# Four layers of a graph network on one core: row maximum and exponentials reordered, and the last four tiles of the second attention step mixed in transposed pairs

## What was changed

In group 0 the row maximum of tile (2, 0) moves ahead of the small operations of `search`, where it stood behind them. On ScalarE the exponentials of (2, 0) move ahead of the second evaluation of group 1, those of (2, 1) behind all of it. In groups 1 and 2 the first `mixed` moves ahead of `evaluate`. In the last group of the second step all four tiles are turned in a row, over two halves of PSUM, two of them into the space of exponentials already used. Then two products of 256 columns, with xa as the weights, give the mixed rows already transposed; one copy replaces four scaled copies and four transposes, and the row sum is divided out on VectorE, behind U2. Two waits of the DMA queue follow.

```diff
         def turned_half(st, g, u):
-            return 0 if u % 2 and (g == NG - 2 or st == 0 and g == NG - 1) else N
+            return 0 if u % 2 and g >= NG - 2 else N
...
+        def turned_at(st, g, u):
+            if st and g == NG - 1 and u >= 2:
+                return e_at(st, g, u - 2)
+            return atT[:, (st * NB + g * GRP + u) % 2, :]
+        PAIR = 2 * P
...
# the DMA queue
-                    sp.wait_ge(sg("ax"), 2 * NB - 1 + at - 2 * GRP)
+                    sp.wait_ge(sg("ax"), 2 * NB - 2)
...
-                    sp.wait_ge(sg("xa_out"), 2 * NB)
+                    sp.wait_ge(sg("z_end"), 1)
...
# ScalarE, group 0
-                        evaluate_early(1, 1, 0)
                         exps(2, 0)
-                        evaluate_early(1, 1, 1)
-                        evaluate_early(1, 1, 2)
+                        for u in range(GRP):
+                            evaluate_early(1, 1, u)
                         exps(2, 1)
-                        evaluate_early(1, 1, 3)
                         continue
...
# ScalarE, groups 1 and 2
                     exps(g + 1, 2)
+                    mixed(g - 1, 0)
                     evaluate(g, EVALS - 1)
-                    mixed(g - 1, 0)
                     exps(g + 1, 3)
...
# ScalarE, end of the second step
-                    turned(NG - 1, 0)
-                    turned(NG - 1, 1)
-                    mixed(NG - 1, 0)
+                    for u in range(GRP):
+                        turned(NG - 1, u)
                     scaled(zb, zb, range(FRONT), "ln5", ACT.Identity)
-                    turned(NG - 1, 2)
-                    mixed(NG - 1, 1)
-                    turned(NG - 1, 3)
-                    mixed(NG - 1, 2)
+                    act.wait_ge(sg("ax"), 2 * NB)
+                    nc.scalar.activation(tail[:, DONE:N].rearrange("p (i c) -> p i c", i=2),
+                                         blocks(ps[:, N:N + 2 * CH], 2)[:, :, 0:PAIR],
+                                         ACT.Copy).then_inc(sg("x_end_out"), 1)
                     scaled(xb, pa, range(FRONT), "ln6", ACT.Relu)
-                    mixed(NG - 1, 3)
                     continue
...
-            copy(tail[:, DONE:N], ps[:, 0:CH], "x_end")
...
# TensorE
+                def mix_pair(i, both):
+                    pe.wait_ge(sg("at_out"), st * NB + NB - GRP + 3 + i)
+                    o = N + i * CH
+                    for j in range(NB):
+                        mm = nc.tensor.matmul(ps[:, o:o + PAIR], xa[:, j, :], both[:, :, j * P:(j + 1) * P],
+                                              start=(j == 0), stop=(j == NB - 1))
+                    mm.then_inc(sg("ax"), 2)
...
+                if st:
+                    for u in range(GRP):
+                        turn_a(NG - 1, u)
+                    mix_pair(0, atT)
+                    mix_pair(1, arena[:, 0:2 * N].rearrange("p (s n) -> p s n", s=2))
+                else:
...
-            for b in range(FRONT, NB):
-                mm = nc.tensor.transpose(ps[:, (b - FRONT) * P:(b - FRONT + 1) * P], pa[:, b, :], ident[:, :])
-            mm.then_inc(sg("x_end"), 1)
...
# VectorE, search
+                if g == 0:
+                    row_max(st, 2, 0)
                 ahead_too = g + 1 < NG
...
-                if g + 2 < NG:
+                if 0 < g < NG - 2:
                     row_max(st, g + 2, 0)
...
# VectorE, end
-            step(v.tensor_tensor(zb[:, end, :], zb[:, end, :], blocks(ps[:, 0:CH], 4), ALU.add))
+            for u in range(GRP):
+                v.scalar_tensor_tensor(out=zb[:, FRONT + u, :], in0=ps[:, u * P:(u + 1) * P],
+                                       scalar=asum[:, (NG - 1) % 2, u:u + 1], in1=zb[:, FRONT + u, :], op0=ALU.mult,
+                                       op1=ALU.add)
+            dve.drain()
```

More of the change, by code:

```diff
@@ L201, in turned_half @@
         def turned_half(st, g, u):
-            return 0 if u % 2 and (g == NG - 2 or st == 0 and g == NG - 1) else N
+            return 0 if u % 2 and g >= NG - 2 else N
         def mixed_at(st, g, u):
-            return (u % 2) * CH if st and g == NG - 1 else turned_half(st, g, u)
+            return turned_half(st, g, u)
+        def turned_at(st, g, u):
[3 more added lines that the diff above has]
+        PAIR = 2 * P
         flags, flagT = small(32), small(32)
@@ L542, in turned @@
                     act.wait_ge(sg("a_turned"), n + 1)
-                    if n >= 2:
+                    if n >= 2 and not (st and g == NG - 1 and u >= 2):
                         act.wait_ge(sg("ax"), n - 1)
                     o = turned_half(st, g, u)
-                    nc.scalar.activation(atT[:, n % 2, :], ps[:, o:o + N], ACT.Copy).then_inc(sg("at_out"), 1)
+                    nc.scalar.activation(turned_at(st, g, u), ps[:, o:o + N], ACT.Copy).then_inc(sg("at_out"), 1)
                 def mixed(g, u):
@@ L655, in _ @@
                     mixed(NG - 1, u)
[L656 to L659, removed]
-            copy(tail[:, DONE:N], ps[:, 0:CH], "x_end")
+                copy(tail[:, DONE:N], ps[:, 0:CH], "x_rest")
+                copy(qT[:, DONE:N], ps[:, N:N + CH], "q_rest")
+                copy(kT[:, DONE:N], ps[:, N + CH:N + 2 * CH], "k_rest")
             for c in range(3):
@@ L926, in turn_a @@
                     if st and g == NG - 1:
-                        if u:
-                            pe.wait_ge(sg("at_out"), n)
+                        if u >= 2:
+                            pe.wait_ge(sg("at_out"), n - 1)
                     elif g >= NG - 2 and u >= 2:
@@ L942, in mix_a @@
                     pe.wait_ge(sg("at_out"), n + 1)
-                    if st and g == NG - 1 and u >= 2:
-                        pe.wait_ge(sg("xa_out"), n - 1)
                     o = mixed_at(st, g, u)
@@ L1019, in _ @@
                     pe.wait_ge(sg("zxa2_out"), 1)
[L1020 to L1026, removed]
+                if st:
[4 more added lines that the diff above has]
+                else:
+                    turn_a(NG - 1, 0)
+                    for u in range(GRP):
+                        if u + 1 < GRP:
+                            turn_a(NG - 1, u + 1)
+                        mix_a(NG - 1, u)
+                    pe.wait_ge(sg("xa_out"), NB)
                     projections(NB - GRP, N - DONE, N, N + CH, "_rest")
-            for b in range(FRONT, NB):
-                mm = nc.tensor.transpose(ps[:, (b - FRONT) * P:(b - FRONT + 1) * P], pa[:, b, :], ident[:, :])
-            mm.then_inc(sg("x_end"), 1)
             for c in range(3):
```

## What the kernel has to compute

```python
def _top_p_attention(X, W1, W2, W3):
    q = X @ W1.T @ W2.T
    k = X @ W3.T
    probs = jax.nn.softmax(q @ k.T / TAU, axis=-1)
    idx = jnp.argsort(-probs, axis=-1)
    sp = jnp.take_along_axis(probs, idx, axis=-1)
    cs = jnp.cumsum(sp, axis=-1)
    keep_sorted = cs - sp < TOP_P
    mask = jnp.zeros(probs.shape, dtype=bool).at[rows, idx].set(keep_sorted)
    A = probs * mask
    return A / jnp.maximum(A.sum(-1, keepdims=True), 1e-12)

for n in range(STEPS):            # 2
    A = _top_p_attention(Xa, W1, W2, W3)
    Xf = R @ Xf
    Xa = A @ Xa
    Z = Z + Xf @ U1[n].T + Xa @ U2[n].T
# then: x + layer norm of (X + Z); layer norm, relu; x + weights @ (h @ W + B)
```

## The kernel as it stood

| what | value |
|---|---|
| median of 3 runs | 1283.2 us (1278.53 to 1286.95) |
| the profiled execution's own time | 1280.46 us |
| its span | 1278.3 us |
| granted TensorE clock, mean | 0.841 of full |
| TensorE busy with matmuls | 857.8 us (67%) |
| VectorE busy | 954.4 us (75%) |
| ScalarE busy | 637.8 us (50%) |
| chain that ended last | VectorE 46%, TensorE 27%, ScalarE 14%, issue 6%, DMA 3% |

### Profiler output for the unedited kernel

One profiled execution on the slowest core, in us unless ns is written; L12 is line 12 of the kernel. 1 busy time (PEld: TensorE's weight loads), 2 busy tenths in 40 slices (PEclk: granted clock), 3 DMA queues, 4 the chain that ended last, 5 costly groups with the idle time before them and its releaser, 6 DMA issues.

```text
span 1278.3 us, 11842 instructions
## 1 busy us (share of the span) xinstructions
PE 857.8 (67%) x3816; PEld 530.5 (42%) x3816; DVE 954.4 (75%) x2081; ACT 637.8 (50%) x728; POOL 40.0 (3%) x57
## 2 busy tenths in 40 slices
PE   3789767938998599976205756658521564765898
PEld 1233355415343344433003646646200353664743
DVE  6899997065768676577998989892798999989420
ACT  5500011024775576546477878723647687862610
POOL 0000000002810000000000000000000000000000
PEclk9989999976999699988557787889755788677899
DMA  8765100066011212120000000000000000120701
GB/s 321 309 248 201 56 0 34 0 273 254 1 66 66 82 79 87 66 113 19 0 0 1 1 1 1 1 1 5 0 1 0 1 1 1 67 99 34 291 5 33
DMA packets 18831, 90.08 MB, mean 70 GB/s; under 512 B 2544, under 2 KB 7888, under 8 KB 8400
## 3 DMA queue, kind: packets, MB, share of 16 engines
q1 hardware_dynamic: 18768, 89.34, 18.1%
HBM read 71.51 MB, written 17.83 MB: 70 GB/s over the span
## 4 chain that ended last, share of the span: by engine, by line
DVE 46%; PE 27%; ACT 14%; issue 6%; DMA 3%; DVEq 3%; SPq 0%; ACTq 0%
DVE matrix_parts L1476 5%; DVE matrix_parts L1594 5%; PE ps L881 4%; PE ps L1067 4%; DVE matrix_parts L1583 4%; ACT matrix_parts L566 3%; PE ps L690 3%; DVE matrix_parts L1373 3%; DVE s L1223 3%; ACT matrix_parts L564 3%; PE ps L947 3%; PE ps L916 2%; PE ps L937 2%; DVE matrix_parts L1227 2%; DVE matrix_parts L1691 2%
## 5 line engine op out<-in xcount | busy, mean ns | idle before, releaser
L916 PE MATMUL ps<-s 64*128 64x512 f32 x256 | 88.4, 826 | 157.3 <-ACT matrix_parts L537 114.2
L423 ACT ACTIVATE arena<-ps 128x512 f32<-128x512 f32 (+3 forms) x24 | 22.5, 952 | 188.2 <-PE ps L731 91.4
L564 ACT ACTIVATE matrix_parts<-matrix_parts 128x2048 f16<-128x2048 f32 x50 | 99.9, 1997 | 32.3 <-DVE matrix_parts L1650 18.9
L916 PEld LDWEIGHTS ps<-s 64*128 64x128 f32 x256 | 29.5, 247 | 202.3 <-ACT matrix_parts L537 130.3
L1373 DVE TENSOR_REDUCE matrix_parts<-ps 128x1 f32<-128x2048 f32 x32 | 73.1, 2288 | 48.0 <-PE ps L916 47.9
L937 PE MATMUL ps<-ident,matrix_parts 128*128 128x128 f32 x416 | 66.0, 328 | 56.9 <-DVE matrix_parts L1691 26.4
L690 PE MATMUL ps<-matrix_parts,s 128*128 (+1 forms) x372 | 87.9, 394 | 18.6 <-DVE matrix_parts L1227 13.7
L566 ACT ACTIVATE matrix_parts<-matrix_parts 128x2048 f16<-128x2048 f32 x50 | 99.4, 1989 | 0.0
L537 ACT ACTIVATE matrix_parts<-ps,matrix_parts 128x2048 f32<-128x2048 f32 x26 | 51.1, 1964 | 92.8 <-DVE matrix_parts L1373 85.5
L947 PE MATMUL ps<-pb,matrix_parts 128*128 128x128 f32 x512 | 76.6, 322 | 30.0 <-ACT matrix_parts L546 30.0
L947 PE MATMUL ps<-pa,matrix_parts 128*128 128x128 f32 x512 | 75.1, 318 | 30.0 <-ACT matrix_parts L546 30.0
(11 more groups left out here) (331 smaller groups left out, 1719.1 us busy)
## 6 DMA issues: line engine op xcount, KB each, us to landing
arena<-in_adj SPq DMA_DIRECT2D x26, 1024.0 KB, 4.9
matrix_parts<-in_adjT SPq DMA_DIRECT2D x16, 1024.0 KB, 7.2
matrix_parts<-layer_weights SPq DMA_DIRECT2D x16, 1024.0 KB, 4.8
layer_weights<-arena SPq DMA_DIRECT2D x12, 1024.0 KB, 3.8
layer_weights<-zb SPq DMA_DIRECT2D x4, 1024.0 KB, 3.8
zb<-in_adj SPq DMA_DIRECT2D x3, 1024.0 KB, 8.2
s<-in_adj SPq DMA_DIRECT2D x3, 1024.0 KB, 8.6
arena<-in_W SPq DMA_DIRECT2D x1, 1024.0 KB, 4.9
```

The costliest lines, as they stand in the source:

```text
L564: nc.scalar.activation(unread_relu, e, ACT.Relu, scale=-1.0, bias=t, accum_out=act_relu[:, u:u + 1]).then_inc(sg("act_sums"), 1)
L916: mm = nc.tensor.matmul(ps[:, o:o + CH], qT[rows, (g * GRP + u) * P:(g * GRP + u + 1) * P], kT[rows, c * CH:(c + 1) * CH], start=True, sto ...
```

## Expected

VectorE was taken to bound the hand-over from first to second group, idling for logits; 5.4 us there plus 5.4 at the end made 10.8 off 1283.2, so 1272.4 us, between 1264 and 1281.

## Measured

The kernel needs nearly the same time, 0.38% less.

The changed kernel takes 1278.50 us (median of 16 runs, 1276.80 to 1281.52) against 1283.76 before (median of 16 runs beside it, 1278.53 to 1286.95). The ratio is 0.9962, with a 95% interval of 0.9950 to 0.9974: 5.3 us faster by the medians, about half of the 10.8 that was forecast. The profiled execution took 1278.18 us, with a span of 1276.0.

A forecast was written before the change was run, and what follows sets the result against it.

The forecast's parts named there:

- 5.4 from the hand-over of group 0 to group 1: Group 0 to 1 in both attention steps: VectorE's waits of 3.65 and 4.00 us should go; 5.4 us booked in all.
- 5.4 from the end of the second step: End of the second step: 2.4 us from VectorE's wait for a root plus 3 us on the path to the messages.
- the 2.7 us booked for each hand-over: Each step's group 0 to 1: gain kept after the wait goes and the following tile's exponential runs behind all four evaluations.
- It had them come at 685 to 687 us: First step, next tile's logits: 16 us of ScalarE work from a candidate about 2 us later; VectorE there at about 685.2.
- 2.4 us for a root: At the end, VectorE waits 2.68 us for a root because the last mixes hold ScalarE; 2.4 us booked as gain.
- nothing stands in ScalarE's way before the root: At the end: with mixing in transposed pairs, none of it delays ScalarE before the root; supports the 2.4 us.
- The second term: Path to the messages at the end: four transposes, a copy and a queue of twelve more leave it; 3 us gained.
- Four transposes, a copy and the messages: Path from 1208.22 to 1215.23, 7.0 us before: one group of four, a copy and 3.25 us of messages need about 4.
- The way to a slower result that the prediction named: ScalarE, taking each first mix before the last evaluation, waits for whole half-clock mixes: 27.6 us, giving 1300; over 1% slower: 0.04.
- The estimate of 6.9 us for a transposed pair: TensorE's mixing at the end: 32 half-products of 256 columns at half of 433 ns, 6.9 us a pair, costing no less.

## Afterwards

### Why the prediction was right in its direction and too large

The prediction booked 10.8 us: 5.4 from the hand-over of group 0 to group 1 in the two attention steps, and 5.4 from the end of the second step. Measured were 5.3, which leaves the time in the slow part of the stated range of 1264 to 1281 us. **The main cause of the outcome is the end: changed alone, it took 1277.13 us against 1284.12 (ratio 0.9950, 0.9931 to 0.9969), as much as the whole change, while the hand-over alone took 1282.95 (0.9992, 0.9980 to 1.0004).**

Stretches of five profiles, from starts of rows in their timelines, in us. "Mask" is the first mask of a group; the scalings are those of the twelve front tiles, behind the roots of the two layer norms. The part ahead of the first row maximum, which no run changed, took 570.6 to 576.5 us in the eight profiles, as large a difference as the change's whole effect; so stretches are compared here and not the times of single profiles.

| stretch | before | before, second profile | hand-over alone | whole change | end alone |
|---|---|---|---|---|---|
| step 1: first row maximum to mask of group 0 | 103.81 | 103.77 | 100.23 | 100.27 | 103.74 |
| to mask of group 1 | 64.55 | 64.55 | 67.22 | 67.08 | 64.49 |
| to first row maximum of step 2 | 150.18 | 150.14 | 149.79 | 149.68 | 149.99 |
| step 2: to mask of group 0 | 102.00 | 102.22 | 99.41 | 99.46 | 100.45 |
| to mask of group 1 | 64.56 | 64.52 | 67.97 | 67.97 | 66.30 |
| to mask of group 3 | 115.88 | 116.43 | 115.63 | 115.64 | 115.18 |
| to the scaling behind the first norm's root | 16.16 | 17.76 | 19.02 | 16.47 | 16.54 |
| to the scaling behind the second norm's root | 14.79 | 15.78 | 15.85 | 12.39 | 12.38 |
| to the final product | 12.05 | 10.41 | 10.44 | 10.93 | 10.96 |

**The step that failed: the 2.7 us booked for each hand-over.** VectorE's waits of 3.65 and 4.00 us for the logits of tile (2, 1) did go, and the first step's mask of group 0 comes 3.5 us earlier. But on the next stretch, to the mask of group 1, 2.5 of them are lost again. The prediction saw where: the exponential of tile (2, 1) now stands behind four evaluations on ScalarE, and the logits of (2, 2) behind it. It had them come at 685 to 687 us, with VectorE there at about 685.2, and kept 2.7 us. They came at 689.12, which is 687.3 when both profiles are counted from the step's first row maximum, 1.81 us later after the change: just past the far end. They took 3.77 us instead of 1.99, and VectorE waited 1.54 us for them; with the 1.99 of before they would have been there in time (an estimate from these rows). Not booked at all were 0.47 us before that and 0.38 at the end of group 1, both for ScalarE's sums. For the first of them, VectorE, rid of its wait, comes 3.6 us sooner, but the last of the four evaluations ends only 1.2 us sooner (683.35 us against 682.77, less the 1.81).

Before, the logits of (2, 2) followed a turn at once; now TensorE idles for 6.17 us first. The stretches of the turn and the logits before, and of turn, idle time and logits after; the columns are stretch, its length, busy us of PE, PEld, DVE, ACT and POOL (instructions), granted clock, DMA share, GB/s:

```profile
677.55:680.86 3.31, 3.31 (x17) 3.15 (x17) 3.31 (x3) 3.31 (x5) 0.00 (x0) 0.55 0.00 0
680.86:682.85 1.99, 1.99 (x9) 0.69 (x8) 1.99 (x3) 1.99 (x4) 0.00 (x0) 1.00 0.00 0
```

```profile
675.83:679.17 3.34, 3.34 (x16) 3.10 (x16) 3.34 (x3) 3.34 (x4) 0.00 (x0) 0.57 0.00 0
679.17:685.35 6.18, 0.01 (x2) 0.01 (x1) 5.16 (x19) 6.15 (x8) 0.00 (x0) 0.74 0.00 0
685.35:689.12 3.77, 3.77 (x9) 1.25 (x9) 1.63 (x11) 1.70 (x1) 0.00 (x0) 0.52 0.01 2
```

The clock granted to the logits is 1.00 before and 0.52 after, so 2.4 GHz against nearly the whole time at 1.2.

In the second step 4.00 us of wait turned into no gain at all: the mask of group 1 comes 167.43 us after the step's first row maximum with the whole change and 166.56 before. The hand-over gains 3.9 us there up to the row maximum of (2, 1) and loses 1.7 up to that of (2, 2), much as in the first step. Another 1.8 go at the row maximum of (3, 1), right ahead of the mask of group 1, which waits 3.65 us instead of 1.85. The rows are those of before, then of the whole change; L916 and L918 are the logits, L1373 and L1384 the row maximum:

```profile
1052.01 1.99 PE L916 MATMUL ps<-s 64*128 64x512 f32 x8 [1.75 <-ACT arena L537]
...
1054.14 2.29 DVE L1373 TENSOR_REDUCE matrix_parts<-ps 128x1 f32<-128x2048 f32 x1 [1.85 <-PE ps L916]
```

```profile
1051.38 3.79 PE L918 MATMUL ps<-s 64*128 64x512 f32 x8 [3.44 <-ACT arena L545]
...
1055.32 2.29 DVE L1384 TENSOR_REDUCE matrix_parts<-ps 128x1 f32<-128x2048 f32 x1 [3.65 <-PE ps L918]
```

These logits, too, were granted 1.00 before and 0.50 after. Ahead of them TensorE did the same mix in 5.47 us at a granted 0.69 before and in 3.84 at 1.00 after, and so was idle for 3.44 us instead of 1.75. This loss is not the hand-over's alone: with the end alone changed, the same row maximum waits 3.66 us. The last 1.3 us were lost at the start of the step, ahead of its hand-over, where the second row maximum waited 3.81 us for its logits at a granted 0.50, against 2.52 at 0.76 before. All four profiles with the new hand-over show 3.8 there; of the four with the old one, three show 2.0 to 2.5 and one 3.8. Why the clock stands so at these two places was not tried.

**The end: 5.4 booked, rightly placed, wrongly split.** Two terms made it up. The first was 2.4 us for a root that ScalarE held up behind the last mixes. From the first norm's scaling to the second's it took 14.79, 15.78 and 15.85 us in the three profiles with the old end, and takes 12.37 to 12.39 in all four with the new one: 2.4 us less than in the profile that the prediction was read from, 3.4 to 3.5 less than in the others. Moving only the third scaled mix of the last group behind the root, in the kernel before, brought this stretch to 12.81 us and the time to 0.9975 of before (0.9957 to 0.9992), so this part is ScalarE's order. That nothing stands in ScalarE's way before the root is not quite so: it waits there for the copy of the pairs, which ends 1.15 us before VectorE is ready for the root.

```profile
1199.55 0.60 ACT L650 ACTIVATE arena<-ps 128x512 f32<-128x512 f32 x1 [5.19 <-PE ps L956]
1201.30 0.21 ACT L417 ACTIVATE lnstd<-lnvar 128x12 f32<-128x12 f32 x1 [1.15 <-DVE lnvar L1153]
```

What the prediction had no term for lies ahead of the first norm's scaling: 16.16, 17.76 and 19.02 us from the last group's first mask with the old end. There ScalarE has to copy two turned tiles and scale a mix, and the time hung on the clock granted to the second turn and the mix behind it: the same 16 transposes took 1.94, 2.54 and 3.65 us, and with the mix 5.53, 7.16 and 8.38, which is all of the difference between the three. In the new end TensorE turns the four tiles with no more than 0.32 us of idle time between them, and this stretch takes 16.5 to 16.6 us in all four profiles. It took 18.83 us where only the third mix was moved. So the end gained here too, except against the profile that the prediction was read from; that part of the gain was not foreseen.

The Trainium skill describes a gate of TensorE's clock in "TensorE: Matmul & The Clock Gate" (Part 1: The HAM clock gate): the clock has two levels that follow the engine's recent activity, and the number of matmuls at the lower one differs from run to run of one kernel. The trace agrees: 1.00 and 0.73 (means over the stretch) were granted to that second turn in two executions of the kernel before, and 0.50 in the one with the hand-over alone, whose instructions there are the same.

The second term, and the second step that failed, was 3 us for a shorter way to the messages. On the average of the profiles it is nothing: 10.93 us from the second scaling to the final product with the whole change, 12.05, 10.41 and 10.44 with the old end. Four transposes, a copy and the messages were booked at about 4 us, but 0.66 and 3.25 already make 3.9, and the copy takes 0.60. Measured from the last four transposes on it was 6.15 us (1206.80 to 1212.95). Two things were missed. The product with U2 stays on that way (1.71 us on the chain of waits), since TensorE's program has it behind the transposes; the copy runs beside it. And TensorE, idle for 4.20 us before the first four transposes, does what follows them more slowly: the first four still took 0.66 us, the next two groups of four 1.11 each. The way with the whole change, and in the second profile of before:

```profile
1202.02:1212.95 10.93, 7.92 (x45) 7.29 (x45) 1.38 (x2) 6.28 (x15) 0.00 (x0) 0.69 0.01 2
```

```profile
1208.10:1218.51 10.41, 7.94 (x72) 7.75 (x71) 1.38 (x2) 7.04 (x17) 0.00 (x0) 1.00 0.90 345
```

45 instructions at 0.69 keep TensorE as busy, 7.92 us, as 72 at 1.00 do, 7.94, nearly all of them on 128 columns. The messages alone took 3.70 us there against 2.84. With the product moved ahead of the transposes the way shrank in the profile by 0.8 us, not by 1.7, for then the messages took 4.58.

The way to a slower result that the prediction named, ScalarE waiting for a whole mix where each group's first scaled mix now stands ahead of the evaluation, did not come: with that mix moved back behind the evaluation the kernel took 1277.26 us (0.9949, 0.9933 to 0.9966), and the way from the first step's first row maximum to the last group's first mask was the same within 0.3 us; so its place costs nothing that can be seen. The estimate of 6.9 us for a transposed pair was near: the two took 7.08 and 7.07.

Put together, by the profiles: the end is 3.2 to 5.5 us shorter (39.79 against 43.00, 43.95 and 45.31), and the hand-over alone brings 1.2 us by its medians, with an interval that includes none. The 5.3 of the whole change lie within that. By the medians the end alone brought 7.0 us, more than the whole change did, but its interval (4.0 to 8.9) and that of the whole change (3.3 to 6.4) overlap. So 5.4 booked for the end is about what it brought, in part by luck: a gain that was not booked made up for one that was booked and did not come.

### What to carry to other kernels

When a wait is removed ahead of a queue that is full for a long time (here ScalarE's, for 18 us), follow the queue to the next consumer and book only what is left there; here 3.5 us became about 1 in the first step and nothing in the second. Price small TensorE work by the clock that it will have after the change: taking work off TensorE, or letting it start later, can cost the rest of its work half its speed. And a profile is one run: a chain of short TensorE bursts with gaps between them can be 2 us longer in the next (43.00 and 45.31 us for the same end here), and what a denser order brings is then larger than the profile lets one see.

### What the runs showed of the hardware

Identical instructions behind an identical gap took 1.94, 2.54 and 3.65 us in three executions, at granted clocks of 1.00, 0.73 and 0.50 (16 transposes of 128 x 128, float32, 2.06 us of idle time before each). The products of 256 columns of one transposed pair, 32 instructions in the trace, took 7.07 us, 221 ns each, at a granted 1.00 beside DMA that moved 424 GB/s in that stretch; that is 0.15 us more than the 6.92 worked out from the final product.
